# Cross-attention on one core: three of eight head pairs scored in quarters of the array, first and last batch rearranged

## The diff under test

In batches 2 to 31, pairs 0, 1 and 2 are scored by head, with stationary tiles of 64 x 64 and 77 moving columns: 16 matmuls for a pair, each on a quarter of the array (rows by head, columns by half of the 128 queries), head 0 into one bank and head 1 into the other. Maxima, exponentials, reciprocals and the division index the small tiles accordingly. TensorE waits for what these scores need ahead of the last chunk of the projection in front of them.

```diff
@@ TensorE
-            def project_queries(b, p, first):
+            def project_queries(b, p, first, score=None):
...
                 for c in range(DC):
+                    if score and c == DC - 1:
+                        scores_may_begin(*score)
                     mm = three_passes(nc, ps_proj[p % 2][:, :], (wq_s[:, 0, c, cols], wq_s[:, 1, c, cols]),
                                       (x_s[:, 0, c, :], x_s[:, 1, c, :]), c == 0, c == DC - 1)
...
+            def scores_may_begin(b, p):
+
+                j = PAIRS * b + p
+                pe.wait_ge(q_ready, j + 1)
+                if p == 0:
+                    pe.wait_ge(keys_ready, 4 * b + 2)
+                if p == KEYS_EARLY:
+                    pe.wait_ge(keys_ready, 4 * b + 4)
+                pe.wait_ge(exp_ready, 2 * j)
+
+            def scores_by_head(p):
+
+                for t in range(QT):
+                    for a in range(2):
+                        head, cols = slice(a * DH, (a + 1) * DH), slice(a * KEYS, (a + 1) * KEYS)
+                        for c in range(2):
+                            toks = slice(c * DH, (c + 1) * DH)
+                            mm = nc.tensor.matmul(ps_s[a][toks, t * KEYS:(t + 1) * KEYS], query_tile(p, t)[head, toks],
+                                                  k_s[head, p, cols], start=True, stop=True)
+                        if t == QT - 1:
+                            mm.then_inc(scores_ready, 1)
...
-                    if one:
+                        project_queries(b, p, past == 0, one if one and by_head(past, one[1]) else None)
+                    if one and by_head(past, one[1]):
+                        scores_by_head(one[1])
+                    elif one:
                         scores(*one, past == 0)
@@ shared
+        SPLIT_PAIRS = 3
+
+        def by_head(past, p):
+
+            return past >= 2 and p < SPLIT_PAIRS
```

```diff
+        ps_end = [banks[0], banks[1], banks[2], banks[3]]
...
+                elif at_end:
+                    pe.wait_ge(exp_ready, 2 * PAIRS * B)
                 else:
                     pe.wait_ge(o_lo, QUADS * (HALVES * b + 1))
...
+                    if at_end and p % HP == 0:
+                        pe.wait_ge(o_lo, QUADS * (HALVES * b + p // HP) + t + 1)
...
             weigh_values(B - 1, 0, False)
-            weigh_values(B - 1, 1, False)
-            output(B - 1, UNITS)
+            weigh_values(B - 1, 1, False, ps_end, True)
+            output(B - 1, [(t, p) for half in range(HALVES) for t in range(QT) for p in range(half * HP, (half + 1) * HP)], True)
```

```diff
+                    elif t == 2:
+                        dve.wait_ge(k_projected, PAIRS * GROUPS)
+                        dve.wait_ge(v_projected, 2 * RT * r + 2 * RT - 2)
+                        x_round_first(nc, dve, g, early, g["x0_rounded"])
+                        x_low_first(dve, g, range(DC // 2, DC), early, g["x0_rounded"], None)
...
+            early, late = slice(0, GROUP - P), slice(GROUP - P, GROUP)
...
-            x_round(nc, dve, g, 0, range(DC))
-            x_low(dve, g, 0, range(DC // 2, DC), g["x_split_v"])
+            x_round_first(nc, dve, g, late, g["x_rounded"])
+            x_low_first(dve, g, range(DC // 2, DC), late, g["x_rounded"], g["x_split_v"])
...
             pool.memset(k_s[:, :, :], 0.0).then_inc(keys_zeroed, 1)
+            pool.memset(prob[:, :, :, :, KEYS:KP], 0.0).then_inc(probs_zeroed, 1)
             pool.memset(v_r[:, KB - 1], 0.0).then_inc(values_zeroed, 1)
-            pool.memset(prob[:, :, :, :, :], 0.0).then_inc(probs_zeroed, 1)
...
-                    if p == 0 and not last:
+                    if p == (0 if past else 1) and not last:
                         x_statistics(nc, dve, g, b + 1, range(QT))
+                    if p == (0 if past else 2) and not last:
                         x_aggregate(nc, dve, g, b + 1)
```

More of the change, by code:

```diff
@@ L111, in build_kernel @@
         x_rounded = sem("x_rounded")
+        x0_rounded = sem("x0_rounded")
         x_split_v = sem("x_split_v")
@@ L169, in x_low, with x_round_first, x_low_first @@
                           ALU.subtract).then_inc(done, 1)
+def x_round_first(nc, dve, g, part, done):
+    for c in range(g["DC"]):
+        dve.wait_ge(g["xT_ready"], c + 1)
+        nc.vector.tensor_copy(g["x_s"][:, 0, c, part], g["x_in"][:, c, part]).then_inc(done, 1)
+def x_low_first(eng, g, chunks, part, rounded, done):
+    for c in chunks:
+        eng.wait_ge(rounded, c + 1)
+        last = eng.tensor_tensor(g["x_s"][:, 1, c, part], g["x_in"][:, c, part], g["x_s"][:, 0, c, part].bitcast(F32),
+                                 ALU.subtract)
+        if done:
+            last.then_inc(done, 1)
 def project_first_queries(nc, pe, g, bank, b):
@@ L334, in _ @@
             x_inverse_deviation(pool, g, 0)
-            x_low(pool, g, 0, range(DC // 2), g["x_split_g"])
+            x_low_first(pool, g, range(DC // 2), slice(0, GROUP - P), g["x0_rounded"], None)
+            x_low_first(pool, g, range(DC // 2), slice(GROUP - P, GROUP), g["x_rounded"], g["x_split_g"])
         @block.vector
@@ L710, in residual, with divide @@
                     pool.tensor_tensor(x_bo[:, t, :], x_bo[:, t, :], bo_b[:, :], ALU.add).then_inc(residual_ready, 1)
-            def divide(b, p):
+            def divide(b, p, heads):
                 for h in range(2):
-                    pr = prob[:, p % 2, 2 * h:2 * h + 2].rearrange("p t a k -> p (t a) k")[:, :, 0:KEYS]
-                    rc = recip[:, p % 2, 2 * h:2 * h + 2].rearrange("p t a -> p (t a)")
+                    if heads:
+                        pr = prob[:, p % 2, :, h, 0:KEYS]
+                        rc = recip[:, p % 2, :, h]
+                    else:
+                        pr = prob[:, p % 2, 2 * h:2 * h + 2].rearrange("p t a k -> p (t a) k")[:, :, 0:KEYS]
+                        rc = recip[:, p % 2, 2 * h:2 * h + 2].rearrange("p t a -> p (t a)")
                     pool.wait_ge(recip_ready, 2 * (PAIRS * b + p) + h + 1)
@@ L726, in batch @@
                 if past >= 1:
-                    divide(b - 1, 7)
+                    divide(b - 1, 7, False)
                 for p in range(1, PAIRS):
@@ L730, in batch @@
                         x_low(pool, g, b + 1, range(DC // 2), x_split_g)
-                    if p == 1 and not last:
+                    if p == (1 if past else 2) and not last:
                         x_inverse_deviation(pool, g, b + 1)
-                    divide(b, p - 1)
+                    divide(b, p - 1, by_head(past, p - 1))
                     if p in (2, 3) and past >= 1:
@@ L741, in _ @@
             batch(B - 1, 2, True)
-            divide(B - 1, 7)
+            divide(B - 1, 7, False)
             residual(B - 1, range(QT))
@@ L774, in copy_keys, with maxima @@
                     nc.vector.tensor_copy(k_s[rows, pairs, cols], k_in[rows, pairs, 0:KEYS]).then_inc(keys_ready, 1)
-            def maxima(b, p):
+            def maxima(b, p, heads):
                 for h in range(2):
                     dve.wait_ge(scores_ready, 2 * (PAIRS * b + p) + h + 1)
-                    nc.vector.tensor_reduce(neg_max[:, p % 2, 2 * h:2 * h + 2, :].rearrange("p t a -> p (t a)"),
+                    nc.vector.tensor_reduce(neg_max[:, p % 2, :, h] if heads else
+                                            neg_max[:, p % 2, 2 * h:2 * h + 2, :].rearrange("p t a -> p (t a)"),
                                             ps_s[h][:, 0:2 * W2].rearrange("p (t k) -> p t k", k=KEYS),
@@ L789, in transpose_probs, with reciprocals, output_low @@
                                     prob[:, p % 2].rearrange("p t a k -> p (t a k)")).then_inc(probs_transposed, 1)
-            def reciprocals(b, p):
+            def reciprocals(b, p, heads):
                 for h in range(2):
                     dve.wait_ge(exp_ready, 2 * (PAIRS * b + p) + h + 1)
-                    nc.vector.reciprocal(recip[:, p % 2, 2 * h:2 * h + 2, :], sums[:, p % 2, 2 * h:2 * h + 2, :]).then_inc(recip_ready, 1)
-            def output_low(b, half):
+                    part = (p % 2, slice(0, QT), h) if heads else (p % 2, slice(2 * h, 2 * h + 2))
+                    nc.vector.reciprocal(recip[:, *part], sums[:, *part]).then_inc(recip_ready, 1)
+            def output_low(b, half, ps_o=ps_o):
                 pairs = slice(half * HP, (half + 1) * HP)
@@ L827, in batch @@
                     if one:
-                        maxima(*one)
+                        maxima(*one, by_head(past, one[1]))
                     if two:
@@ L832, in batch @@
                         copy_keys(b, 1, 2 * PAIRS * b if past else None)
-                    if p in (5, 6) and not last:
+                    if p in (5, 6) and past and not last:
                         shift_x(b + 1, 2 * p - 10)
                         shift_x(b + 1, 2 * p - 9)
+                    if p == 6 and not past:
+                        for c in range(DC):
+                            shift_x(b + 1, c)
                     if p == 5 and not last:
```

(49 more changed lines are left out.)

## The program it belongs to

```python
xs = layernorm(state, ln_gamma, ln_beta)          # state   32 x 512 x 512
xc = layernorm(context, ln_gamma, ln_beta)        # context 32 x  77 x 512
q = split_heads(xs @ Wq + bq)                     # 16 heads of 64
k = split_heads(xc @ Wk + bk)
v = split_heads(xc @ Wv + bv)
scores = jnp.einsum('bhqd,bhkd->bhqk', q, k) * scale
attn = jax.nn.softmax(scores, axis=-1)
o = jnp.einsum('bhqk,bhkd->bhqd', attn, v)
o = o.transpose(0, 2, 1, 3).reshape(B, S, N_HEADS * D_ATT)
return o @ Wo + bo + state
```

## The kernel as it stood

| | |
|---|---|
| Time, median of 3 runs | 2174.33 us (2173.8 to 2175.26) |
| Profiled execution, its own time | 2173.24 us |
| Its span | 2171.3 us |
| Busy: PE, PEld | 2117.1 us (98%), 1799.5 us (83%) |
| Busy: DVE, ACT, POOL | 1283.0 us, 1028.9 us, 685.8 us |
| Mean granted TensorE clock | 0.992 |
| Chain that ended last | PE 85% |

### Profiler output for the unedited kernel

The page is one execution under the profiler, slowest core; times in us unless marked ns, Lnnn a source line. Parts: engine busy times, 40 slices in busy tenths (PEclk is TensorE's granted clock), DMA queues, the critical chain, the costliest instruction groups (busy, mean ns, idle before and its releaser), DMA issues.

```text
span 2171.3 us, 58659 instructions
## 1 busy us (share of the span) xinstructions
PE 2117.1 (98%) x21536; PEld 1799.5 (83%) x21536; DVE 1283.0 (59%) x2727; ACT 1028.9 (47%) x4735; POOL 685.8 (32%) x793
## 2 busy tenths in 40 slices
PE   6999879999999999999999999999999999999998
PEld 5888668888888888888888888888888888888886
DVE  7333356566666666666666666666666666666642
ACT  3222145555555555455455555455555545554551
POOL 2000123333333333333333333333333333333331
PEclk9999989999999999999999999999999999999999
DMA  7333323334443334334333344443343343343421
GB/s 248 121 112 130 106 70 83 97 93 102 106 106 99 98 99 103 93 98 106 84 100 102 87 101 106 106 101 98 99 103 95 94 106 90 93 106 89 100 59 54
DMA packets 187220, 219.61 MB, mean 101 GB/s; under 512 B 51632, under 2 KB 115120, under 8 KB 187184
## 3 DMA queue, kind: packets, MB, share of 16 engines
q1 hardware_dynamic: 178544, 198.13, 35.9%
q10 hardware_dynamic: 8640, 20.98, 2.5%
HBM read 132.00 MB, written 54.53 MB: 86 GB/s over the span
## 4 chain that ended last, share of the span: by engine, by line
PE 85%; DVE 1%; SPq 0%; ACT 0%; issue 0%; DMA 0%; POOL 0%; ACTq 0%; DVEq 0%; POOLq 0%
PE bank L38 22%; PE bank L40 21%; PE bank L39 21%; PE bank L956 12%; PE bank L976 9%; SPq L652 0%; ACT prob L895 0%; DMA x_in<-in_x 0%; DVE o_s L801 0%; DVE x_stats L129 0%; POOL prob L718 0%; DVE x_in L757 0%; DMA x_n<-x_in 0%; POOL x_rstd L147 0%; DVE neg_max L779 0%
## 5 line engine op out<-in xcount | busy, mean ns | idle before, releaser
L718 POOL TENSOR_TENSOR prob<-prob,recip 128x308 f32<-128x308 f32 x512 | 385.6, 764 | 1136.0 <-DVE recip L794 1136.0
L895 ACT ACTIVATE prob<-bank,neg_max 128x77 f32<-128x77 f32 x2048 | 633.8, 338 | 194.6 <-DVE neg_max L779 194.5
L882 ACT ACTIVATE q_s<-bank,bq_c 128x512 f32<-128x512 f32 x256 | 176.0, 688 | 713.5 <-PE bank L40 684.3
L895 ACT ACTIVATION_READ_ACCUMULATOR prob<-bank,neg_max 128x1 f32 x2048 | 444.3, 217 | 0.0
L779 DVE TENSOR_REDUCE neg_max<-bank 128x4 f32<-128x308 f32 x512 | 238.1, 476 | 312.9 <-PE bank L956 304.4
L38 PE MATMUL bank<-wo_s,o_s 128*128 128x512 f32 x1024 | 420.9, 411 | 1.4 <-DVE o_s L801 1.4
L38 PE MATMUL bank<-x_s,wq_s 128*128 128x512 f32 x1024 | 409.3, 400 | 7.3 <-POOL x_s L168 7.0
L39 PE MATMUL bank<-x_s,wq_s 128*128 128x512 f32 x1024 | 401.1, 392 | 0.0
L40 PE MATMUL bank<-x_s,wq_s 128*128 128x512 f32 x1024 | 400.3, 391 | 0.0
L40 PE MATMUL bank<-wo_s,o_s 128*128 128x512 f32 x1024 | 400.2, 391 | 0.0
L39 PE MATMUL bank<-wo_s,o_s 128*128 128x512 f32 x1024 | 398.9, 390 | 0.0
(11 more groups left out here) (79 smaller groups left out, 1950.3 us busy)
## 6 DMA issues: line engine op xcount, KB each, us to landing
v_r<-v_scratch SPq DMA_DIRECT2D x128, 256.0 KB
x_bo<-in_x SPq DMA_DIRECT2D x32, 1024.0 KB, 5.8
out<-o_out SPq DMA_DIRECT2D x128, 256.0 KB, 2.1
x_in<-in_x SPq DMA_DIRECT2D x124, 256.0 KB, 4.2
x_n<-x_in SPq DMA_DIRECT2D x496, 64.0 KB, 2.1
v_scratch<-v_st ACTq DMA_DIRECT2D x20, 512.0 KB, 3.8
k_scratch<-k_st ACTq DMA_DIRECT2D x40, 256.0 KB, 2.0
k_in<-k_scratch SPq DMA_DIRECT2D x32, 308.0 KB, 3.2
```

The lines of the kernel that those rows point to most:

```text
L718: pool.tensor_tensor(pr, pr, rc[:, :, None].to_broadcast([P, 4, KEYS]), ALU.mult).then_inc(probs_ready, 1)
L882: nc.scalar.activation(q_s[:, p % 2, :].rearrange("d (t q i) -> d q t i", t=QT, q=QUADS), ps_proj[p % 2][:, :].rearrange("d (q t i) -> d q ...
L895: last = nc.scalar.activation(prob[:, p % 2, t, a, 0:KEYS], ps_s[h][:, n * KEYS:(n + 1) * KEYS], ACT.Exp, bias=neg_max[:, p % 2, t, a:a + ...
```

## On the chip

Faster: a run takes 1.5% less time than it did.

The changed kernel takes 2141.38 us (median of 4 runs, 2139.77 to 2142.77), the kernel before 2174.8 us beside it (2173.8 to 2176.68). The ratio is 0.9847, 95% interval 0.9835 to 0.9859: 1.5% faster, 33 us. The profiled execution took 2142.77 us with a span of 2140.9 us, so the traces differ by 30.4 us (2171.3 - 2140.9).

The account below looks back on a forecast made before the run. The prediction took TensorE, busy 98% of the span, to bound the kernel. Its terms summed as 2174.3 - 40 (quarters) + 2 (lost slack) - 6.4 (end) - 7 (start) = 2123 us, range 2111 to 2142.

Parts of the forecast that it names:

- quarters run side by side: Scores of a pair in middle batches: small tiles overlap on TensorE as in the values, nearly 7 at a time there.
- The quarters' term: Scores in middle batches: a pair takes 0.6 instead of 1.05 us, saving 0.45; three pairs in 30 batches save 40 us.
- quarters paced by their weight loads: Scores by head: 64 x 64 weight loads set 25 ns an instruction, a pair takes 0.8 us, the kernel 2141.
- the start: First batches: moving VectorE's statistics and rounding x early cuts TensorE's 6.4 us wait for exponentials; perhaps 7 us saved in all.
- 2 us back: Middle batches: copies of the first half of the values lose slack, costing 2 us; moved waits should hold nothing up.
- The end: Last values and output: free banks remove waits of 3.21 and 1.41 us and the slow stretch, saving 6.4 us.
- The other side: Scores by head: quarters don't overlap, a pair takes 2.1 us, 90 pairs add 95 us, about 2255 us; slower 0.04.

## Looking back

### Why the prediction came out high on the gain, inside its range

The forecast was 2123 us, the measured time 2141.38, just inside the range of 2111 to 2142. The direction was right and so was the step that quarters run side by side; the sizes of the terms were not. The quarters' term was mis-sized most, and the last batch was missing from the sum. The measured time meets the 2141 us that the prediction gave for quarters paced by their weight loads, 25 ns an instruction or 0.8 us a pair. That is chance: 32 instructions more in the same visit took 0.54 us, 17 ns each, and no row of the trace shows 25 ns. That the time fell inside the range is in part luck too, as the start gave 3.3 us more than its term and the range ends 0.6 us above the measured time.

**The quarters, 0.45 us a pair, 40 us: wrong size, and the main cause of both the gain and the shortfall.** They gave 23 us in the loop. The prediction took the pace of the values (192 instructions on eighths of the array in 2.98 us, 87% of what eight abreast would give) as an efficiency and applied it to 32 instructions. It is no efficiency but a fixed price: in the second microsecond of one half of the values 72 instructions begin, 13.9 ns each, where eight abreast would be 13.6. The quarters do run four abreast at the full rate, a wave of 77 columns each 0.067 us, 0.53 us a pair. With the quarters issued twice over in one visit, a pair took 0.54 us more. With each pair scored in two visits instead of one, same matmuls, the kernel took 2172.51 instead of 2141.38 us and each further visit cost 0.37 us. That price is paid by going from full-size matmuls to small tiles and back; full-size fp32 scores at the same place pay none (1.06 us, of which 1.05 are their columns). Pair 2 stands between full-size ones and pays it all: 1.06 us became 0.91, 0.15 saved. Pairs 0 and 1 stand ahead of the weighted values, which are small tiles themselves and paid about half of the price before: 0.34 saved of the 0.52 that the columns could give, so 0.18 more are paid. That is 0.8 us a batch (58.36 to 57.55) where 1.35 were expected. The Trainium skill, TensorEngine Tiling (Array Packing), section Key Properties, says that changing the tiling mode drains TensorE, and that different tiles can load weights and multiply in parallel; these traces fit both: the waves are of four, and behind the last wave 0.18 us pass before the next work begins, where a wave takes 0.067. They put 0.37 us on a whole visit in fp32 between fp32r matmuls.

**2 us back by waits moved ahead of the last chunk and copies with less slack: did not happen.** TensorE waits for nothing from 400 to 2043 us.

**The last batch: not in the sum.** The prediction let the quarters save there what they save in the loop. In the profiled execution the stretch from the last batch's first values to the last values took 59.56 us instead of 54.14, through a gap of 3.16 us in a run of short matmuls without waits and a granted clock of 0.54 for the 6.58 us behind it. The gap is in the supply of instructions: it moves with the code, 24 matmuls later when 48 instructions ahead of it are taken out, and one block of code arrives in it, while the loop, 28 batches long, fetched one. Quarters in the last batch alone gave 2159.01 us against 2159.74 without any, so they cost nothing by themselves. What costs is where a block of code happens to end, and the longer loop moves that: with the quarters issued twice over in the loop, 192 instructions more, the gap stood 64 instructions later. Its length varies without a known cause: with the same number of matmuls, each pair scored in two visits, it took 2.09 us instead of 3.16. With the last batch scored whole, a gap of 2.30 us stayed and the kernel took 2140.05 us, only 1.3 less. The profiled execution was the slowest of four, 1.4 us above the median, so the 5.4 us are those of one execution.

**The end, 6.4 us: mis-sized; 2.4 in the changed kernel, 3.0 with the first and last batch rearranged and no pair in quarters.** The waits for the banks (3.21 us) and for the copies (1.41) went as foreseen, and the first output matmul came 11.7 us after the start of the last values instead of 14.85. But 384 short matmuls now come in one run, and the supply of code tears it: a gap of 3.55 us (2.04 before), and behind it 134 matmuls that take 4.42 us at a granted clock of 0.50, where 192 take 2.98 at full clock; the prediction had counted that slow stretch as recovered.

**The start, "perhaps 7": mis-sized low; 10.3 us, 10.1 with no pair in quarters.** The wait of 6.4 us for exponentials is gone; a wait of 6.4 us for the next batch's x came in, but all waits of the first batches together fell by 7.8 us, and the granted clock there rose from 0.84 to 0.89.

**The other side, quarters one after another, 2.1 us a pair and 2255 us:** the waves of four rule it out, a pair takes 0.91.

The sum as measured in the traces: 10.3 + 23.1 - 5.4 + 2.4 = 30.4 us. With the first and last batch rearranged and no pair in quarters the kernel took 2159.74 us, so of the 33 us about 14 to 15 are the rearranged first and last batch and 18 the quarters, the loss in the last batch included.

### What to carry to other kernels

Price small tiles on TensorE by visit, not by instruction: the columns at full rate, abreast, plus a fixed price for each change of tile shape, and so put them next to work that has small tiles already (0.34 us a pair saved there, 0.15 between full-size matmuls). A rearrangement that strings short matmuls together in code that runs once should be checked for gaps put down to "issue" with a packet of the instruction queue in or just ahead of them; the loop here had none in 28 batches. Where a gap precedes work, look at the granted clock behind it before counting its cost.

### What the runs showed of the hardware that had not been expected

- Tiles of 64 x 64 run four abreast at the whole column rate (a wave of 77 fp32 columns each 0.067 us), with 32 weight loads hidden; a change from full size and back costs 0.37 us. Ahead of 32 x 64 tiles the net price is 0.18.
- Straight-line code is fetched in blocks; TensorE goes through the 384 instructions of one half of the values in 2.98 us. In five gaps of the traces before and after a block began to arrive 2.2 to 2.5 us before TensorE went on. The loop of 1,424 matmuls and weight loads fetched one block in 28 batches. The length of a loop moves the gaps behind it: 192 instructions more moved one by 64.
- What a gap does to the clock doesn't follow from its length: one of 2.30 us left the granted clock at 1.00 over the 4.60 us behind it, one of 3.16 was followed by 0.54 over 6.58 us, but one of 2.09 (two visits for each pair) by 0.64 over 4.74 and one of 1.84 (quarters twice over) by 0.60 over 4.32.
